# A DLRM interaction tower on one core: transposes, layer 1 and late products reordered on three engines, ten dummy matmuls fewer

**Trace summary.** How to read it: one execution, slowest core, us unless ns; L and a number is a source line. 1 busy time by engine, 2 the same in 40 slices (tenths; PEclk the granted TensorE clock), 3 DMA queues, 4 the chain that set the end, 5 groups by cost and what they waited for, 6 DMA issues and landing times.

```text
span 121.5 us, 4164 instructions
## 1 busy us (share of the span) xinstructions
PE 107.0 (88%) x1823; PEld 89.5 (74%) x1823; DVE 70.2 (58%) x128; ACT 53.7 (44%) x139; POOL 70.6 (58%) x79
## 2 busy tenths in 40 slices
PE   4999999999999999756589997899979996399992
PEld 4678677676686877535389895899868895399990
DVE  6499969999999992087640106327376460015422
ACT  4293393963964830465640029151455233234021
POOL 5778677776767777776777777677776000000000
PEclk9999999999999999999958999999999999859999
DMA  3983775669698212122212212121211100000000
GB/s 79 282 336 109 272 225 168 204 188 312 136 363 289 57 51 57 49 65 51 67 50 54 61 43 65 49 66 47 61 53 49 27 0 5 0 5 5 0 0 1
DMA packets 5667, 12.15 MB, mean 100 GB/s; under 512 B 2301, under 2 KB 2301, under 8 KB 5650
## 3 DMA queue, kind: packets, MB, share of 16 engines
q1 hardware_dynamic: 3186, 7.15, 18.0%
q0 software_dynamic: 2304, 4.72, 14.4%
q10 hardware_dynamic: 160, 0.02, 0.1%
HBM read 11.89 MB, written 0.00 MB: 98 GB/s over the span
## 4 chain that ended last, share of the span: by engine, by line
PE 54%; DVE 24%; issue 8%; POOL 6%; ACT 4%; DMA 3%; POOLq 0%; DVEq 0%
DVE onehot L238 19%; PE p_ab L532 17%; PE p_gram L511 7%; PE p_cd L518 6%; POOL rows L222 5%; DVE lo L246 3%; PE p_cd L537 3%; PE p_ab L570 3%; DMA rows<-tbl,idx_sb 3%; PE p_ab L463 3%; PE p_cd L570 3%; PE p_et L488 3%; PE p_gram L565 2%; PE p_gram L449 2%; PE p_cd L471 2%
## 5 line engine op out<-in xcount | busy, mean ns | idle before, releaser
L222 POOL DMA_INDIRECT rows<-tbl,idx_sb x72 | 68.9, 957 | 22.1 <-issue 21.3
L238 DVE TENSOR_TENSOR onehot<-p_gram,prow 128x2048 fp32r<-128x2048 f32 (+1 forms) x16 | 31.6, 2014 | 2.8 <-PE p_gram L449 1.8
L176 DVE COPY z<-p_gram 27x112 f32<-27x112 f32 (+2 forms) x80 | 19.5, 244 | 13.7 <-PE p_gram L511 12.7
L176 ACT COPY z<-p_gram 27x112 f32<-27x112 f32 (+2 forms) x80 | 18.0, 225 | 16.0 <-PE p_gram L511 11.0
L532 PE MATMUL p_ab<-z,w_sb 128*128 128x128 f32 x168 | 21.1, 286 | 0.0
L532 PEld LDWEIGHTS p_ab<-z,w_sb 128*128 128x128 f32 x168 | 20.5, 202 | 0.5 <-issue 0.3
L511 PE MATMUL p_gram<-ct 128*27 128x28 f32 (+1 forms) x1024 | 13.3, 192 | 5.4 <-ACT ct L167 2.2
L511 PEld LDWEIGHTS p_gram<-ct 128*27 128x27 f32 (+1 forms) x1024 | 11.0, 102 | 8.0 <-issue 5.5
L167 ACT COPY ct<-p_et 128x512 f32<-128x512 f32 (+1 forms) x15 | 8.1, 542 | 18.1 <-PE p_et L488 18.1
L488 PE MATMUL p_et<-ident,rows 128*128 128x128 f32 x72 | 11.6, 285 | 1.9 <-DMA rows<-tbl,idx_sb 1.9
L488 PEld LDWEIGHTS p_et<-ident,rows 128*128 128x128 f32 x72 | 8.7, 145 | 3.6 <-issue 2.4
(11 more groups left out here) (47 smaller groups left out, 94.7 us busy)
## 6 DMA issues: line engine op xcount, KB each, us to landing
tab<-pick_tables SPq DMA_DIRECT2D x8, 512.0 KB, 3.6
w_sb<-w SPq DMA_DIRECT2D x5, 256.0 KB
rows<-tbl,idx_sb POOLq DMA_INDIRECT x72, 3.3
w_sb<-w SPq DMA_DIRECT2D x2, 512.0 KB
z<-xz SPq DMA_DIRECT2D x4, 70.0 KB
xt_sb<-xt SPq DMA_DIRECT2D x1, 256.0 KB
idx_sb<-idx SPq DMA_DIRECT2D x1, 27.0 KB, 3.6
ids_sb<-pick_ids ACTq DMA_DIRECT2D x1, 16.0 KB
```

The costliest lines, as they stand in the source:

```text
L176: last = copy(z[QP * j:QP * j + f1, j0:j1, b0:b0 + CLASS_B], products[QP * s:QP * s + f1, j, j0:j1, :])
L222: pool.indirect_dma_start(out=rows[:, (t % 2) * G + g, :], out_offset=None, in_=tables[g], in_offset=bass.IndirectOffsetOnAxis(ap=idx_sb[: ...
L238: nc.vector.tensor_tensor(onehot[k % 2][:, c0:c1, :], p_gram[k % 2][:].rearrange("p (a b) -> p a b", a=1).broadcast_to([P, c1 - c0, B]), p ...
```

**Starting point.**

- median of 3 runs: 122.97 us (121.6 to 124.22)
- the profiled execution: 123.29 us, of which the trace spans 121.5 us
- PE busy: 107.0 us, 88%
- DVE busy, ACT busy: 70.2 us (58%), 53.7 us (44%)
- POOL, gathers at L222: 72 of 957 ns each, 68.9 us busy, 21.3 us of idle time put down to "issue"
- copies to `z` at L176: 80 on DVE of 244 ns each, 80 on ACT of 225 ns each
- chain that ended last, by engine: PE 54%, DVE 24%, issue 8%, POOL 6%, ACT 4%, DMA 3%

**Computes.**

```python
e = jnp.stack([tbl_0[ids[:, 0]], ..., tbl_25[ids[:, 25]]], axis=1)        # 512 x 26 x 128
combined = jnp.concatenate([e, r_dense_x[:, None, :]], axis=1)            # 512 x 27 x 128
interact = jnp.einsum('bfd,bgd->bfg', combined, combined)
z = interact[:, _TRIU_I, _TRIU_J]                                         # 512 x 351
h = jnp.concatenate([z, r_dense_x], axis=1)
h = jnp.maximum(h @ W_top1 + b_top1, 0.0)
h = jnp.maximum(h @ W_top2 + b_top2, 0.0)
y = h @ W_top3
```

**Patch.** On TensorE, `transposes(1, 4)` comes ahead of `products(0, 1)`, `transposes(2, 1)` behind `layer1(0, 0)`, and `layer1(1, 0)` ahead of `transposes(2, 4)`, `layer3(0)` and `products(2, 0)`. In the tail, the four early parts of the last turn's layer 1, which stood in a row behind `late_products(1)` and `layer3(2)`, are spread: two around `layer2(2)`, one between the two late units and one behind them; `transposes(3, 4)` and `layer3(2)` come between the second and `late_products(0)`. VectorE's and ScalarE's lists are reordered to go with it. The dummy transposes become 10, 5 and 5 where they were 12, 6 and 12.

```diff
@@ -51,7 +51,7 @@
 PAIRS_OF_PICKS = len(PICKED) // 2
 
 DVE_K = [7] * len(PICKED)
-WARM_UP = 12
+WARM_UP = 10
 
 XZ_PAD = 16
 LOADS = len(PICKED) + 2
@@ -298,16 +298,16 @@
             bank(1, 3)
             products(0, 1)
             products(1, 0)
+            relu_h1(0)
             bank(2, 1)
-            relu_h1(0)
+            products(1, 1)
+            bank(2, 3)
             relu_h2(0)
-            bank(2, 3)
-            products(1, 1)
             relu_h1(1)
+            copy_y(0)
             products(2, 0)
-            copy_y(0)
+            bank(3, 1)
             products(2, 1)
-            bank(3, 1)
             relu_h2(1)
             early_products(0)
             relu_h1(2)
@@ -416,11 +416,11 @@
             bank(1, 4)
             products(0, 1)
             act.wait_ge(s_w, 16 * LOADS)
+            products(1, 0)
             bank(2, 0)
-            products(1, 0)
+            products(1, 1)
+            relu_h1(0)
             bank(2, 2)
-            relu_h1(0)
-            products(1, 1)
             relu_h2(0)
             bank(2, 4)
             products(2, 0)
@@ -431,10 +431,10 @@
             relu_h2(1)
             early_products(0)
             early_products(1)
+            relu_h1(2)
+            relu_h2(2)
             bank(3, 4)
-            relu_h1(2)
             late_products(0)
-            relu_h2(2)
             late_products(1)
             act.wait_ge(s_h2p[N2 - 1], LAST)
             for n in range(1, N1, 2):
@@ -570,6 +570,10 @@
                 return nc.tensor.matmul(last_h1[n], w1_sb[:, g, n * P:(n + 1) * P], z[:, g, samples(LAST)], start=(g == 0),
                                         stop=(g == JB - 1))
 
+            def early_layer1(n):
+                for g in range(JE):
+                    last_layer1(n, g)
+
             pe.wait_ge(s_ident, 2)
             keep_busy(WARM_UP)
             pe.wait_ge(s_select, 1)
@@ -580,7 +584,7 @@
             keep_busy(WARM_UP // 2)
             pe.wait_ge(s_gap, 1)
             spread(1, 1)
-            keep_busy(WARM_UP)
+            keep_busy(WARM_UP // 2)
             pick(0)
             transposes(0, 0)
             pick(1)
@@ -599,24 +603,24 @@
             transposes(1, 2)
             products(0, 0)
             transposes(1, 3)
+            transposes(1, 4)
             products(0, 1)
-            transposes(1, 4)
             pe.wait_ge(s_column[PAIRS_OF_PICKS - 1], 2)
             products(1, 0)
             transposes(2, 0)
-            transposes(2, 1)
             pe.wait_ge(s_w, 16 * LOADS)
             pe.wait_ge(s_xz, 16 * QUADS)
             layer1(0, 0)
+            transposes(2, 1)
             products(1, 1)
             layer1(0, 1)
             transposes(2, 2)
             transposes(2, 3)
             layer2(0)
+            layer1(1, 0)
             transposes(2, 4)
             layer3(0, p_y)
             products(2, 0)
-            layer1(1, 0)
             transposes(3, 0)
             layer1(1, 1)
             products(2, 1)
@@ -629,24 +633,22 @@
             layer3(1, p_y)
             transposes(3, 3)
             layer1(2, 1)
-            transposes(3, 4)
-
             for u in range(UNITS):
                 pe.wait_ge(s_z_dve[u], TURNS)
                 pe.wait_ge(s_z_act[u], TURNS)
+            pe.wait_ge(s_h1[0], LAST)
+            early_layer1(0)
+            layer2(2)
+            early_layer1(1)
+            transposes(3, 4)
+            layer3(2, p_y)
             for b in range(3, BANKS):
                 bank_copied(LAST, b)
             late_products(0)
-            layer2(2)
+            pe.wait_ge(s_y, LAST)
+            early_layer1(2)
             late_products(1)
-            layer3(2, p_y)
-            pe.wait_ge(s_h1[0], LAST)
-            pe.wait_ge(s_h1[1], LAST)
-            for n in range(N1):
-                if n == 2:
-                    pe.wait_ge(s_y, LAST)
-                for g in range(JE):
-                    last_layer1(n, g)
+            early_layer1(3)
             for u in range(UNITS):
                 pe.wait_ge(s_late_z_dve[u], 1)
                 pe.wait_ge(s_late_z_act[u], 1)
```

**Effect.** Run time went down by 3.1%.

The changed kernel takes 118.46 us (median of 4 runs, 118.36 to 118.88); the kernel before, run beside it, takes 123.55 us (121.6 to 124.22). The ratio is 0.9693, with a 95% interval of 0.9592 to 0.9794: faster, by about 3%. Executions of one kernel differ in how long TensorE is granted half its clock; the ratios leave the most disturbed executions out, and two of the experiments have no ratio for that reason.

A forecast was written before the change was run, and what follows sets the result against it. TensorE, busy 88% of the span, was taken to bound the kernel. Terms 3.4 + 0.7 - 1.5 + 1.7 - 1.0 = 3.3 us, raised to 4.5 us for the chance that the stop goes: 118.5 us, range 115.0 to 121.8 us.

The forecast's parts named there:

- The first step: Bank 1 of turn 2: filling TensorE's 1.91 us wait removes 3.4 us with slow clock and transposes; 1.5 us given back.
- The second step: At the start: seven dummies instead of twelve ahead of the first pick, counted as 0.7 us gained, an estimate.
- The third step: Tail: 1.7 us gained from layer 2 at full clock, nothing for the 2.21 us stop, 1.0 us lost on copies.
- the uncovered copies: Tail: only one early part covers the copies behind the second late unit, eight of about 0.2 us per engine; 1.0 us lost.

**Why the prediction was right about the time and wrong about half of its terms.**

**The main cause.** The kernel became faster because of the new order of its tail. With that alone it took 118.85 us beside 122.01 us for the kernel before (ratio 0.9778, 0.968 to 0.9876); the whole change took 118.46 us (ratio 0.9693). With the tail and the fewer dummies, but turns 1 and 2 in the old order, it took 118.31 us beside 121.35 us (0.9718, 0.9624 to 0.9812). A higher granted clock is not all of it: at a mean granted clock of 0.985 or 0.986, in one set of runs, the new tail alone took 119.15 and 119.37 us and the kernel before 120.99 to 121.23 us, some 1.9 us more.

**Why the tail pays.** Before, the last transposes and the first late unit put 256 TensorE instructions in a row, nearly all of them short matmuls and their weight loads, and the next block of instructions was not there when they were done: TensorE stood 2.21 us, went on 1.40 us after the end of a transfer of 16 KB of instructions, and in the profiled execution then ran layer 2 at half clock, 3.61 us for 1.95 us. The new order puts layer 2 and parts of layer 1 between. From the start of the last layer 1 of turn 2 to the end, the span went from 24.25 us (97.25 to 121.5) to 21.48 us (95.02 to 116.5), 2.8 us less. The terms are the stop, 2.21 to 0.66 us; the clock in layer 2, 1.66 us; the wait for ScalarE's copy of the last bank, 0.77 to 0.24 us; against them 0.59 us of new wait for VectorE's copies and 0.4 us, because the early parts in four pieces take 5.3 us instead of 4.9 us. That makes 1.55 + 1.66 + 0.53 - 0.59 - 0.4 = 2.75 us. The largest term, the clock, does not come with every stop: with the fewer dummies alone TensorE stood 1.80 us inside layer 2, and the layer ran at full clock.

**What of the tail matters.** For the stop, it is that no long run of small matmuls is left. Moving layer 2 alone ahead joined the two late units into one run; a stop of 2.11 us came back in the second, and the kernel took 120.79 us beside 122.01 us. Leaving layer 2 between the units and moving two early parts ahead left one stop of 0.38 us, and the kernel took 119.33 us beside 121.35 us. For the time it stays open: the one execution with layer 2 alone ahead that had full clock throughout took 118.57 us, about as long as the whole new tail at full clock (118.27 and 118.56 us) and less than with two early parts ahead (119.23 to 119.36 us). Whether the long run costs time other than by the clock behind its stop is not shown.

**The first step, the wait for gathered rows, failed.** The prediction counted 3.4 us for the wait of 1.91 us and the slow clock behind it, less 1.5 us given back farther on: 1.9 us. Undoing this part left the time where it was (118.31 us, ratio 0.9718, for 118.46 us, ratio 0.9693), and alone it showed no gain (124.36 us beside 122.01 us). The wait did go, but TensorE, now ahead, met late blocks of instructions instead: a new stop of 1.40 us in the products ahead and three of about 0.8 us behind. At the end of the stage nothing is left of the gain: from the end of the picks to the start of the last layer 1 of turn 2 it took 47.87 us after the change, and 47.63 us with the new tail alone, which has the old order here. What was given back was nearly all, and not to rows that had not landed, as the prediction had it.

The trace of before shows why the wait had little to give: a new block of instructions begins right behind it (blocks follow each other every 256 instructions). Its transfer ran from 58.16 us for 1.47 us, and in the stops of the eight traces work went on 1.24 to 1.59 us after the end of the transfer. By these numbers, as an estimate, the block was there at 60.9 to 61.2 us, and TensorE went on at 61.26 us; with the rows in time, at most 0.4 us of the 1.91 us were to be won. With the new order alone no rows were waited for, but TensorE stood 0.99 us at this block and went on with layer 1 at 61.32 us.

The second error in this step was to tie the slow clock to the wait. With the new tail alone the same wait of 1.90 us stood in the same place, and layer 1 behind it took 3.29 us at full clock; after the change the wait was gone and layer 1 took 4.85 us. In one stretch that holds this layer the granted clock was 0.73 after the change and 1.00 with the new tail alone, in this order (columns: stretch in us, its length, busy time of PE, PEld, DVE, ACT and POOL, granted clock, DMA share, GB/s):

```profile
57.00:66.00 9.00, 8.21 (x210) 7.77 (x207) 3.35 (x11) 2.56 (x9) 6.84 (x8) 0.73 0.22 55
```

```profile
57.00:66.00 9.00, 6.91 (x233) 6.17 (x232) 3.45 (x11) 2.80 (x10) 6.87 (x8) 1.00 0.20 55
```

The clock of one trace is that of one execution; what decides when it falls stays open here. So does what the new order of turns 1 and 2 would be worth at full clock: none of the eight executions that have it ran without half clock (mean granted clock 0.931 to 0.985).

**The second step, the dummies, stays open.** The prediction counted 0.7 us. The cut alone took 120.69 us beside 122.01 us, a ratio of 0.990 (0.976 to 1.004) that does not tell it from nothing. In the traces its worth depends on the execution. With all the dummies the picks ended at 47.26 to 47.30 us in three executions, and at 48.40 and 48.42 us in the two whose first eight matmuls of the first pick took 3.60 and 3.66 us, where the other three took about 2.4 us for them. With fewer dummies the picks ended at 47.02 to 47.29 us in three executions, though the first eight took 2.93 to 3.44 us. So the cut was worth 0.3 us at most beside executions of the first kind, and 1.1 to 1.4 us beside those of the second.

**The third step, the tail, was right in kind and too small.** The prediction took the stop for a late load of instructions, which the spacing of 256 and the transfers of 16 KB bear out, and counted 1.7 us for the clock in layer 2, which the trace shows (1.66 us). It counted nothing for the stop, which shrank by 1.55 us, did not see the 0.53 us at the last bank or the 0.4 us for the early parts in pieces, and put 1.0 us on the uncovered copies, where 0.59 us was measured.

**The sum.** 4.5 us was forecast from 123 us, and that 118.5 us was met at 118.46 us is in part luck: errors cancelled, and the kernel before itself had medians of 123.55, 122.01 and 121.35 us in three sets of runs. The tail was given 0.7 us, where the two traces show 2.77 us and the run of the tail alone 3.2 us. Some 1.2 us had been added for the chance that the stop goes, and that was the part that came true. Turns 1 and 2 and the start were given 2.6 us. Between the two profiled executions 2.23 us went there (1.25 us up to the end of the picks, 0.98 us from there to the last layer 1 of turn 2), but executions with the old order differ by about as much among themselves: 1.16 us in the first part (47.26 to 48.42 us) and 1.23 us in the second (47.62 to 48.85 us). So this part is not shown to come from the change.

**What to carry to other kernels.**

A stop that the profile puts down to nothing, inside a run of hundreds of tiny matmuls, may be the next block of instructions: count the engine's records to it, and if the stops lie at one fixed spacing, put long instructions among the small ones. Moving one long piece may leave the stop, if it joins two dense runs: here it stayed at 2.11 us. A wait for data that is taken away ahead of a dense run may only bring that run to its late instructions sooner, so a gain is to be counted at the end of the stage and not at the wait.

**What the runs showed of the hardware.**

- The stops that the profile puts down to "issue" inside runs of like matmuls lie a multiple of 256 TensorE records apart. Before the change the one in the late units of the last turn was 2.21 us long; with layers between the units' matmuls it was 1.02 us or less. The transfers of 16 KB beside them took 0.88 to 1.51 us, and work went on 1.24 to 1.59 us after their end. From the start of one block of 256 records to the start of the next, no less than 3.25 us went by in any of the eight traces.
- The granted clock differs between executions of the same instructions. Layer 1 behind a wait of 1.9 us for rows took 4.43 us in one execution (granted clock 0.81 from 57 to 66 us) and 3.29 us in another (1.00), with all TensorE work ahead of it the same.
